# Attention masks built pair by pair under the first mixture, and the bias sums of the last attention moved

## What was changed

In the mixture the comparison and the scalings of `neg_len` are made for one pair of tiles at a time (an eighth of the table), behind expert group `down1` of each pair, the last pair too; `neg_mask` likewise in eighths, its last eighth together with its first. The separate call behind pair 0 is gone. In the last attention the sum of `x` and `l3_bo` over all 16 tiles, which stood behind the values of pair 0, is made in two pieces (4 tiles, then 12) in the part for pair 1. In its first and last pair ScalarE stores both halves of the first turned probabilities ahead of the second exponential. At the end the sums of `x` and `l3_bout` are made for tiles 0 to 7 ahead of the last heads' division and for tiles 8 to 13 ahead of the last pair's residual sum and statistics, where the latter stood behind them.

```diff
-                def converts():
+                def casts():
                     v.tensor_copy(lensf[:], lens_i)
                     v.tensor_copy(ternw[:], tern_i)
...
-                    v.tensor_tensor(neg_len[:].rearrange("p (b k) -> p b k", k=S),
-                                    iseq[:, None, :].to_broadcast([P, B, S]),
-                                    lensf[:, :, None].to_broadcast([P, B, S]), ALU.is_ge)
-
-                def masks():
-
-                    v.tensor_scalar(neg_len[:], neg_len[:], -NEG, None, ALU.mult)
-                    v.tensor_scalar(neg_mask[:], mask_u8, -NEG, None, ALU.mult)
-                    v.drain().then_inc(converted, 1)
+
+                def key_masks(p):
+
+                    v.tensor_scalar(cols(neg_mask, p), cols(mask_u8, p), -NEG, None, ALU.mult)
+
+                def masks(p):
+
+                    v.tensor_tensor(cols(neg_len, p).rearrange("p (b k) -> p b k", k=S),
+                                    iseq[:, None, :].to_broadcast([P, 4, S]),
+                                    lensf[:, bass.ds(4 * p, 4)][:, :, None].to_broadcast([P, 4, S]), ALU.is_ge)
+                    v.drain()
+                    v.tensor_scalar(cols(neg_len, p), cols(neg_len, p), -NEG, None, ALU.mult)
...
-                        if ring is s.body and isinstance(p, int) and j == 1:
-                            converts()
+                        if j == 1:
+                            if ring is s.body and isinstance(p, int):
+                                casts()
+                                key_masks(PAIRS - 1)
+                            masks(p)
+                            if ring is s.body:
+                                key_masks(p)
+                            if ring is s.last:
+                                v.drain().then_inc(converted, 1)
                     v.drain()
...
                 combine(s.body, 0, 0)
-                masks()
                 prog[att1][5](v)
...
-                store_probs(act, ring, i, 0, halves=(0,))
+                store_probs(act, ring, i, 0, halves=(0,) if ring is s.body else (0, 1))
                 soft_exp(act, p, 1, 8.0 ** -0.5, h3)
-                store_probs(act, ring, i, 0, halves=(1,))
+                if ring is s.body:
+                    store_probs(act, ring, i, 0, halves=(1,))
...
+            def bias_summed(tiles):
+                v.tensor_tensor(x_all[:, tiles, :], x_all[:, tiles, :], row("l3_bo", tiles.stop - tiles.start), ALU.add)
+
             def part(ahead, j, ring, i, p, turn):
...
                 if ring is s.epi:
                     values(ring, i, p)
+                if ahead is s.one:
+                    bias_summed(slice(0, 4))
+                    v.drain()
                 end3[0](v, s, p - 1)
                 if ring is not s.epi:
                     values(ring, i, p)
+                if ahead is s.one:
+                    bias_summed(slice(4, TILES))
 
             values(s.one, 0, 0)
-            v.tensor_tensor(x_all[:], x_all[:], row("l3_bo", TILES), ALU.add)
             part(s.one, 0, s.body, 0, 1, False)
...
+            end3[2](v, slice(0, TILES // 2))
             divided(s.epi, 0, "o_last")
-            end3[2](v, slice(0, TILES // 2))
+            end3[2](v, slice(TILES // 2, TILES - 2))
             end3[0](v, s, PAIRS - 1)
-            end3[2](v, slice(TILES // 2, TILES - 2))
             end3[1](v, s, PAIRS - 1)
```

## What the kernel has to compute

```python
x = x + L0_xattn(norm(x), ctx, ctx, ...)
# first mixture: 8 experts, top 2 of them weighted per token
logits = x @ router_w.T
topk_logits, topk_idx = top_k(logits, 2);  probs = softmax(topk_logits)
out = einsum('eth,te->th', gelu(x @ w1 + b1) @ w2 + b2, combine)
x = x + out
# attention masked by lengths: keys k >= len[b] are out
scores = where(arange(S)[None, :] < lens[:, None], q @ k.T / 8, -1e9)
# decoder layer, self and cross attention, masked by a byte per key
sim = where(mask[:, None, None, :], -float_max, q @ k.T / 8)
...
# last attention: 16 heads of 8, no mask at S = 64
x = x + (softmax(Q @ K.T / sqrt(8)) @ V) @ Wo.T + bo
# last layer: one scale per tensor, from max |norm(x)| over all tokens
x_q = round(norm(x) * 32767 / max|norm(x)|) ...
x = x + quantised(gelu(x_q @ W_in + b_in)) @ W_out + b_out
```

## The kernel as it stood

| what | before |
|---|---|
| median of 3 runs | 1124.57 us (1124.46 to 1126.37) |
| profiled execution, its own time | 1127.0 us |
| its span | 1125.3 us |
| TensorE busy | 994.2 us, 88% |
| VectorE busy | 790.0 us, 70% |
| ScalarE, GpSimd busy | 556.7 us, 235.5 us |
| TensorE waiting for VectorE's L1109 in the first mixture | 7.6 us in 6 waits, the longest 4.2 |
| `neg_len` comparison over 128 x 2048 (L1084) | 2.28 us |
| `neg_mask` conversion over 128 x 2048 (L1091) | 1.22 us |
| GpSimd's root L363, mean of 64 | 713 ns |
| TensorE waiting for L2510 from 985 to 1062 us | 5.8 us in 6 waits, the longest 2.6 |

### Profiler output for the unedited kernel

One profiled execution on the slowest core, in us unless ns is written; L12 is line 12 of the kernel. 1 busy time (PEld: TensorE's weight loads), 2 busy tenths in 40 slices (PEclk: granted clock), 3 DMA queues, 4 the chain that ended last, 5 costly groups with the idle time before them and its releaser, 6 DMA issues.

```text
span 1125.3 us, 33301 instructions
## 1 busy us (share of the span) xinstructions
PE 994.2 (88%) x12405; PEld 796.2 (71%) x12405; DVE 790.0 (70%) x1896; ACT 556.7 (49%) x1068; POOL 235.5 (21%) x247
## 2 busy tenths in 40 slices
PE   4778999988999997899989999988999888879887
PEld 4557888866777776788868878766778776556546
DVE  6777767487777776556396677566776668887877
ACT  1543434644655553433456565544656553445533
POOL 4662222122222221422010000000000002235300
PEclk9899999999999998999999999999999999999989
DMA  9300000000000000000000000000000000000001
GB/s 361 148 1 1 0 0 0 1 1 2 1 0 0 0 0 2 1 1 1 1 2 1 0 0 0 1 2 2 0 0 0 1 2 1 1 1 0 1 1 38
DMA packets 5925, 16.21 MB, mean 14 GB/s; under 512 B 729, under 2 KB 4962, under 8 KB 5218
## 3 DMA queue, kind: packets, MB, share of 16 engines
q1 hardware_dynamic: 5858, 15.29, 3.5%
HBM read 14.24 MB, written 1.05 MB: 14 GB/s over the span
## 4 chain that ended last, share of the span: by engine, by line
PE 57%; DVE 15%; issue 13%; DVEq 9%; ACT 3%; POOL 2%; POOLq 0%; ACTq 0%
PE banks L1819 9%; PE banks L1892 5%; PE banks L1864 5%; PE banks L1526 4%; PE banks L973 3%; PE banks L1852 3%; PE banks L1221 3%; PE banks L1569 2%; PE banks L1880 2%; PE banks L1441 2%; PE banks L1643 2%; PE banks L1556 1%; DVE xn L341 1%; PE banks L1609 1%; DVEq L1979 1%
## 5 line engine op out<-in xcount | busy, mean ns | idle before, releaser
L1827 ACT ACTIVATE work<-banks 128x512 f32<-128x512 f32 x128 | 74.9, 600 | 70.6 <-PE banks L1819 70.6
L363 POOL TENSOR_TENSOR rstd<-var,nhalf 128x2 f32<-128x2 f32 x64 | 45.7, 713 | 296.1 <-DVE var L334 288.8
L1422 ACT ACTIVATE work<-work 128x1024 f32<-128x1024 f32 x64 | 67.8, 1060 | 46.6 <-DVEq L1418 29.1
L1819 PE MATMUL banks<-xT_all,weights 128*128 (+1 forms) x384 | 86.2, 380 | 2.3 <-ACT work L1941 1.8
L1975 DVE TENSOR_TENSOR work<-banks,neg_mask 128x512 f32<-128x512 f32 x64 | 40.7, 686 | 63.7 <-PE banks L1852 62.3
L1819 PEld LDWEIGHTS banks<-xT_all,weights 128*128 128x128 f32 x384 | 71.6, 190 | 13.7 <-ACT work L1941 2.6
L1011 ACT ACTIVATE work<-banks,weights 128x256 f32<-128x256 f32 x128 | 53.6, 473 | 54.5 <-PE banks L963 53.7
L1448 ACT ACTIVATE work<-banks 128x512 f32<-128x512 f32 x128 | 68.1, 603 | 11.4 <-PE banks L1441 7.7
L973 PE MATMUL banks<-weights,work 128*128 128x128 f32 x512 | 64.7, 280 | 8.1 <-DVE work L1109 7.6
L973 PEld LDWEIGHTS banks<-weights,work 128*128 128x128 f32 x512 | 62.4, 195 | 12.2 <-ACT work L1011 6.2
L1892 PEld LDWEIGHTS banks<-weights,work 128*128 128x128 f32 x512 | 58.4, 191 | 14.8 <-ACT work L1941 14.8
(11 more groups left out here) (349 smaller groups left out, 2284.6 us busy)
## 6 DMA issues: line engine op xcount, KB each, us to landing
weights<-wpack SPq DMA_DIRECT2D x1, 5381.5 KB, 32.3
weights<-wpack SPq DMA_DIRECT2D x1, 2060.0 KB, 12.9
weights<-wpack SPq DMA_DIRECT2D x1, 2049.0 KB, 17.3
weights<-wpack SPq DMA_DIRECT2D x1, 1160.5 KB, 19.7
x_all<-x_in SPq DMA_DIRECT2D x2, 512.0 KB, 4.8
ctxT_all<-ctxT_in SPq DMA_DIRECT2D x1, 1024.0 KB, 6.1
out<-x_all SPq DMA_DIRECT2D x8, 128.0 KB, 1.8
rows<-rows_in SPq DMA_DIRECT2D x1, 832.0 KB
```

The costliest lines, as they stand in the source:

```text
L1422: act.activation(sm[:, u, :], sm[:, u, :], ACT.Exp, scale=scale).then_inc(h["exp"].sem, 1)
L1819: ins = pe.matmul(bank(ring.bank(f"qk{c}"))[:, j * PT:(j + 1) * PT], wt[:, 2 * (c % 4) + j, :], cols(src, p), start=True, stop=True)
L1827: act.activation(dst.rearrange("p c t -> p (c t)"), bank(ring.bank(f"qk{c}")), ACT.Copy) \
```

## Forecast, written ahead of the run

TensorE was taken to bound the kernel almost everywhere, but to wait for VectorE at the change's three places. Gains of 2.4 (mixture), 1.2 (last attention) and 0.7 (end) summed to 4.3 us, hence 1120.3 us, between 1118.7 and 1122.5.

## Timing with the edit

About level: a run takes 0.41% less time than it did.

| what | before | after |
|---|---|---|
| median | 1124.97 us (7 runs, 1124.46 to 1127.30) | 1120.87 us (7 runs, 1118.65 to 1123.62) |
| ratio, 95% interval | | 0.9959 [0.9945, 0.9973] |
| profiled execution, its own time | 1127.0 us | 1120.89 us |
| its span | 1125.3 us | 1119.2 us |

By the ratio the change takes 4.6 us off, between 3.0 and 6.2. The two profiled executions stand 6.1 us apart, more than that, as the one of before was about 2 us above its median. So the traces are read by stretches, and not by their spans.

A forecast was written before the change was run, and what follows sets the result against it.

The forecast's parts named there:

- Taking the two scalings of the full mask tables (2.45 us) from the front of pair 1's wait gives back 2.4 us: First mixture, pair 1: without the scalings of 1.23 and 1.22 us, TensorE's 4.24 us wait should shrink by 2.4 us.
- The eighths of the masks are free, as VectorE idles there: First mixture, each pair: about 0.9 us of eighths start behind `down1`, where VectorE idles 3.30 us, so cost nothing.
- The other possibility: First mixture: eighths not hidden, 0.9 us on TensorE's wait in seven later pairs, 6.3 us lost, time 1126.6 us.
- The bias sum's move gains a net 1.2 us: Last attention, start: moving the 2.29 us sum gives back about 2.4, its second piece takes back 0.8 to 1.6.
- the first free in an idle of VectorE: Last attention, start: the sum's first piece, 0.6 us, fits in an idle of VectorE.
- The second piece was to find an idle of 0.94 us: Last attention, start: 12 tiles, about 1.7 us, meet 0.94 us of VectorE idle before the next scores, taking back 0.8.
- a worse case of 1.6 us: Last attention, start: the second piece takes back up to 1.6 us if GpSimd's spreading of the keys holds it up.
- The last root takes its usual time, 0.6 us gained, and the rest of the end nearly nothing: End: root falls from 1.33 us to its usual time, mean 0.71, gaining 0.6; ScalarE's earlier store leaves 0.1.
- The sum of 8 tiles: End: this 1.23 us before the last heads' division eats nearly all of the microsecond from ScalarE's earlier store, leaving 0.1.

The follow-up runs named there:

- the split alone: The kernel before with TensorE's pair 1 of the mixture written out ahead of the loop, nothing else changed: 1123.67 us against 1124.11, ratio 0.9987 [0.9965, 1.0008].

## Review

### Why the sum came out right while its terms did not

**The main cause of the measured time is the mixture's part (the attention masks made in eighths, pair by pair), partly undone by the bias sum of the last attention cut into two pieces.** The whole change measured 1120.87 us against 1124.97, 4.6 us less by the ratio. With the mixture's part alone the kernel took 1119.57 us against 1125.01, ratio 0.9944, 6.3 us less. With the bias pieces alone it took 1128.52, ratio 1.0031, 3.5 us more. With the new order at the end and ScalarE's earlier store alone it took 1122.33, ratio 0.9983, 1.9 us less, though that interval just includes no change.

**"Taking the two scalings of the full mask tables (2.45 us) from the front of pair 1's wait gives back 2.4 us": right in mechanism, sized too small.** TensorE's wait fell from 4.24 to 1.62 us, that is by 2.6. But the wait also had a price behind it: the next 16 products took 3.65 us at a granted clock of 0.52 (the lower level, 1.2 GHz) and take 2.05 us at 1.00 now, 1.6 less. Together that is 4.2 us, and pair 1's stretch went from 18.0 to 13.7 us, by 4.3. The clock's share was measured by itself: with VectorE's work unchanged, and 3.7 us of idle TensorE products put into the wait, the slow 16 took 2.02 us and the stretch went from 17.8 to 16.2 us. The prediction left this term of 1.6 us out, although the row it rested on showed 16 products in 3.65 us, where other groups of 16 in the same timeline take 1.95.
The Trainium skill, in "TensorE: Matmul & The Clock Gate", section "What's actually happening", has it that the throttled state is the default and activity releases it; the trace agrees, with 0.52 granted behind the 4.24 us wait and 1.00 behind the wait filled with products.

**"The eighths of the masks are free, as VectorE idles there": right.** The rest of the mixture lasts 122.9 us in both traces, and the pieces of pair 1 (0.41, 0.29 and 0.29 us) end 0.80 us before VectorE's next products come. The other possibility, that they lie on TensorE's wait in each of seven pairs and cost 6.3 us, did not come about.

**"The bias sum's move gains a net 1.2 us": wrong in sign; this is the step that failed.** The sum of 2.29 us was to leave the front of pair 1's scores in two pieces, the first free in an idle of VectorE. The wait of 2.58 us that the sum caused did fall to 0.40. But the first piece was taken for 0.6 us; it takes 2.12 us, since it begins 0.33 us after GpSimd's spreading of the keys, which holds it. Cut from 4 tiles to 2 it still took 1.85 us; in both cases it ended where GpSimd's first instruction of 1.90 us ended and the piece's own time, 0.57 or 0.29 us, was added (to 0.02 us). So it is held, and not just slowed. Behind it stand the statistics of pair 0 and, what matters, the masking of the values, which TensorE needs for the heads of pair 1: a new wait of 1.52 us. The second piece was to find an idle of 0.94 us; VectorE came late, none was left, and its 2.01 us delay the next softmax whole, so that TensorE waits 1.27 us for the transposes of pair 1, where it waited 0.56. Together the pieces take 4.13 us of VectorE, where the whole sum took 2.29.
And behind the wait of 1.52 us the clock was granted at 0.50 for 10.2 us, where in the trace with the mixture's part alone it stayed at 1.00 from 1000 to 1010 us. With the first piece cut to 2 tiles the mean clock of the opening was near that of the kernel before (0.95 against 0.94), and there the waits stand bare: 0.40, 1.26 and 2.88 us against 2.58 and 0.56 before, 1.4 us more, and the opening lasts 31.9 us against 30.6, 1.3 more. The opening of the last attention lasts 31.9 to 32.8 us in the three traces that have the pieces, and 27.7 to 30.6 in the six that have not. In three of these six the wait behind the whole sum was itself shorter, 0.94, 1.63 and 1.67 us, as TensorE came late from slow products, so that less than 2.2 us was there to gain. The prediction did name GpSimd's hold, but for the second piece, as a worse case of 1.6 us.
The Trainium skill, in "SBUF — State Buffer", section "Who interferes with whom", says that a VectorE instruction with two SBUF inputs contends with a GpSimd instruction that reads SBUF; the trace agrees: the piece has both inputs in SBUF, and halving it from 4 tiles to 2 took off just 0.27 us.

**"The last root takes its usual time, 0.6 us gained, and the rest of the end nearly nothing": the root is right, the rest open.** The root went from 1.33 to 0.69 us once no bias sum of VectorE ran beside it. The sum of 8 tiles did stand in front of the last heads' division as forecast: TensorE's wait behind that division went from 0.58 to 1.62 us. The end lasts 67.6 to 68.1 us in the three traces with the new order and 68.6 to 71.7 in the six without, so more than 0.7 may be in it; the time with this part alone, 1.9 us less with an interval from 3.8 less to 0.1 more, does not decide it. Part of the difference is six idle products that took 4.36 us before and 2.84 after; before, the last layer's first product started 1.5 us after its input was ready. Two traces without the new order also show a short end, 68.6 us, so this part may be the clock's place alone and can't be put down to the change.

So the forecast of 1120.3 us came close by luck, as its errors cancelled. By the three parts timed alone the mixture was undervalued by 3.9 us (2.4 against 6.3, of which 4.3 is seen in its stretch), the end by 1.2 (0.7 against 1.9, within scatter), and the last attention was overvalued by 4.7 (a gain of 1.2 against a loss of 3.5).

**What stays open.** The kernel with 8 idle products in pair 1's wait took 1119.15 us, 5.4 us less than before, and the one with the same split of TensorE's loop and no products 1.5 us less than before. Pair 1 explains 1.6 of the 3.9 between them. The intervals overlap, and one kernel's executions differ by several us (1119.54 to 1128.68 for the split alone). In part they go with the clock: of 31 executions of the kernel before, the 15 with a mean granted clock of 0.977 or less have a median of 1126.23 us, the 15 with 0.979 or more 1124.25. For the same reason the 6.3 us of the mixture's part may hold more than the 4.3 seen in its stretch, or only scatter, and so may the 3.5 us of the bias pieces: with the smaller first piece 1.3 us were lost at a like clock, and what the rest is, lower clock or scatter, was not separated.

### What to carry to other kernels

A wait of the matmul engine can cost more than its length, by the slow products behind it (1.6 us behind a wait of 4.24 here): read the duration of the next group against like groups, and count that too when work is taken from in front of it. Before work is moved into an idle stretch of VectorE, look at what GpSimd does there and at what stands behind the new place, since the idle time of a trace shows only that the engine is free and not that its operands' ports are. When several moves are made at once, time each alone: here one of them cost 3.5 us inside a change that was 4.6 us faster.

### What the runs showed of the hardware that was not expected

- Idle products in a wait kept the clock at 1.00 behind it, and not overrunning the wait mattered: 3.72 us of them in a 4.1 us wait took 1.6 us off pair 1's stretch, 7.17 us of them in a 4.24 us wait added 1.1 to it.
- A sum over 128x256 took 1.85 us and one over 128x512 took 2.12 us beside GpSimd's multiplication, where the whole 128x2048 took 2.29 us alone. Both waited for the end of GpSimd's instruction, and GpSimd's next one then took 2.35 and 2.08 us, where 1.90 is usual.
- The hold runs the other way too: GpSimd's root over 128x2 took 1.33 us beside a VectorE sum that had begun 0.17 us before it, and 0.69 us without.
- Writing one pair of a TensorE loop out, with the same work, changed the pauses for issue at a line some 470 us later from 22.3 to 17.0 us (21.5 to 24.2 in six traces without, 15.5 to 18.1 in three with it), without a clear change of the time.
